# Embedding phase of a fused token-mixing kernel: row writes on two queues, patches ahead of weights, a later wait in the first attention

## Chip, cores and metric

One core of one Trainium2 chip runs the whole program. The metric is the device time of one execution in microseconds (us), as the median of repeated runs. The engines are named as the profile names them: PE (TensorE matmul), PEld (its weight load), ACT (ScalarE), DVE (VectorE), POOL (GpSimd) and SP (SyncE); a q behind a name (SPq) is that engine's queue of instructions that issue DMAs.

## What is computed

Thirty-two images and thirty-two texts become 32 sequences of 114 tokens (1 class token, 36 image patches, 77 words) of width 256, which then pass through attention, a routed expert layer, a second attention and a quantised feed-forward layer. Only the embedding and the start of the first attention are touched here.

```python
patches = x.reshape(bsz, C, G, P, G, P).transpose(0, 2, 4, 1, 3, 5).reshape(bsz, 36, 768)
proj = jnp.einsum('bnk,dk->bnd', patches, W) + b
h = jnp.concatenate([cls, proj], axis=1) + pos_embedding      # (32, 37, 256)
h = jnp.concatenate([h, take(embeddings, x_txt, axis=0)], axis=1)   # (32, 114, 256)
h = h + attn0(layernorm(h))     # 16 heads of 16, causal, with biases
h = h + ffn0(layernorm(h))      # 4 of 64 experts
h = h + attn1(layernorm(h))     # 16 heads of 64
h = h + ffn1(layernorm(h))      # fake-quantised SwiGLU
```

## The kernel before

The hidden state H stays in SBUF for the whole program: token position on the partitions, batch and width behind. Phases follow one another, each a block that all engines leave together: the embedding (`embed`, its block opens at L1873), the first attention, a short scaling of weights, the experts, the second attention, the last layer. Attention runs in 16 slots of two batches (a Pair) each.

In `embed` the 36 x 32 patch vectors are nine tiles of 128 (NT = 9). A tile has six matmul steps of 128 x 256 in f32 (TOK_K = 6, L1928), which the records show as twelve matmuls. Four PSUM buffers take the products; DVE adds the position table and writes a row tile of 128 x 256 (L1965). A row tile holds four groups of 32 rows (P // B = 4), and each group goes to its place in H by one DMA of 32 KB, so there are 36 of them: L1905 for tile 0 (each lands on one partition of H: token positions 33 to 36 of all batches) and L1907 for tiles 1 to 8 (each lands on partitions 1 to 32 of one batch; tile n carries batches 4(n-1) to 4(n-1)+3).

SP's program in `embed`, in order: the indices (L1876), the embedding weight W (L1877), patch tiles 0 and 1 (L1880), the attention biases (L1884), the position table and its addend (L1885, L1886), then patch tiles 2 to 8 with the raw weights of the first attention and of the hash between them (L1891: a_o behind patch 2, a_v behind 3, a_qk behind 4, f_hash behind 5), three bias rows (L1894, each behind a step of DVE), three small constants (L1896), the class token (L1899), and then the 36 row writes, tile by tile, each tile behind DVE's count rows_done. At the end (L1910) SP waits until every one of these transfers has landed, and only then does the block close.

POOL issues twelve gathers of word rows (L317). ACT makes bf16 high halves of the raw weights in chunks of up to 768 columns (L1942; seven chunks: two of a_o, one of a_v, three of a_qk, one of f_hash), and copies a small table, iota, from PSUM at the end (L1944). DVE makes the low halves (L1969): one chunk after each row tile, from tile 0 on, each behind ACT's chunk.

In the first attention, DVE's slot (`slot16`) begins with the moments of the next pair (L341) and ends with the low halves of q and k (L860) and the residual of the slot before, which the first slot does not have. The arrays E that hold its scores lie in the memory of f1_x, in columns 0 to 3647; in `embed` the nine patch tiles lie there, and row tiles have an array of their own, tok_rows.

Of the kernel before, what the change touches and what calls it, by code (L numbers as in the profile page):

```python
# [5 lines left out]
ALU = mybir.AluOpType  # L6
# [358 lines left out]

def attention(nc, name, H, c, w, HD, sb, psum, sem, final=None, late=None, room=None, words=None):

# [118 lines left out]
    with block:  # L486
# [334 lines left out]
        def _(dve):  # L821
# [95 lines left out]
            def slot16(p):  # L917
                moments(p)
                largest(p, 0)
                aggregate(p)  # L920
                subtract(p, 0)
                rows(p)
                low_half(p, "oT", 0)
                inverse(p, 3, back=True)
                low_half(p, "oT", 1)
                largest(p, 1)
                subtract(p, 1)
                residual(p, 0)
# [12 lines left out]
                inverse(p, 2)  # L941
                subtract(p, 3)
                low_half(p, "qk", 2)
                low_half(p, "qk", 3)
                residual(p, 1)

            def slot64(p):
# [819 lines left out]
def program(nc, t, out):  # L1767

    with ExitStack() as whole:
# [26 lines left out]
        with ExitStack() as s3:  # L1796
# [6 lines left out]
            with ExitStack() as s2:  # L1803
# [5 lines left out]
                with ExitStack() as s1:  # L1809
# [4 lines left out]
                    idx = f1["dT"][0:NTXT].rearrange("p a n -> p (a n)").bitcast(I32)[:, 0:B]  # L1814
                    words_late = [sem(f"words_late{k}") for k in range(2)]
                    with ExitStack() as s0:
                        embed(nc, t, H, c, made, plain, split, f1, a0, idx, EARLY,
                              opened(s0, nc.sbuf_tensor), opened(s0, nc.psum_tensor), sem)
                    with ExitStack() as s0:
                        attention(nc, "a0_", H, c, a0, 16, opened(s0, nc.sbuf_tensor), opened(s0, nc.psum_tensor),  # L1820
                                  opened(s0, nc.semaphore),
                                  late={"split_src": t["f0_late"], "split": f0_late, "look_src": t["a1_late"], "range": a1["range"]},
                                  room=f1["x"][:].rearrange("p b d -> p (b d)"),
                                  words=(words_late, lambda pool, b: gather_words(pool, t, H, idx, b)))
                with ExitStack() as s0:
# [13 lines left out]

def embed(nc, t, H, c, made, plain, split, f1, a0, idx, early, sb, psum, sem):  # L1840

# [4 lines left out]
    add = sb("tok_add", [P, 2, D], F32)  # L1846
    rows = sb("tok_rows", [P, NT, D], F32)
# [6 lines left out]
    idx_in, W_in, pos_in, words_in, tokens_in, plain_in = (sem(n) for n in (  # L1854
        "idx_in", "W_in", "pos_in", "words_in", "tokens_in", "plain_in"))
    patches_in = [sem(f"patches_in{k}") for k in range(NT)]
    pos_done, proj_done, rows_done, iota_done = sem("pos_done"), sem("proj_done"), sem("rows_done"), sem("iota_done")
# [13 lines left out]
    chunks = [(w, a, min(a + CHUNK, w[0].shape[1])) for w in weights for a in range(0, w[0].shape[1], CHUNK)]  # L1871

    with nc.Block() as block:  # L1873
        @block.sync
        def _(sp):
            sp.dma_start(idx, t["idx"]).then_inc(idx_in, 16)  # L1876
            sp.dma_start(W[:], t["tok_W"]).then_inc(W_in, 16)  # L1877

            def patch(n):
                sp.dma_start(patches[:, n].rearrange("p k n -> p (k n)"), t["patches"][n]).then_inc(patches_in[n], 16)  # L1880
# [19 lines left out]
            for n in range(NT):  # L1900
                sp.wait_ge(rows_done, n + 1)
                for k in range(P // B):
                    src = rows[k * B:(k + 1) * B, n, :]
                    if n == 0:
                        sp.dma_start(H[1 + B + k:2 + B + k, :, :], src).then_inc(tokens_in, 16)  # L1905
                    else:
                        sp.dma_start(H[1:1 + B, (n - 1) * (P // B) + k, :], src).then_inc(tokens_in, 16)  # L1907
# [13 lines left out]
        def _(pe):  # L1921
            pe.wait_ge(W_in, 16)
            for n in range(NT):
                pe.wait_ge(patches_in[n], 16)
                if n >= 4:
                    pe.wait_ge(rows_done, n - 3)
                for k in range(TOK_K):
                    m = pe.matmul(ps[n % 4][:, 0:D], patches[:, n, k, :], W[:, k, :], start=(k == 0), stop=(k == TOK_K - 1))  # L1928
                m.then_inc(proj_done, 1)
# [17 lines left out]
        def _(dve):  # L1947
# [13 lines left out]
            dve.wait_ge(pos_done, 2)  # L1961
            for n in range(max(NT, len(chunks))):
                if n < NT:
                    dve.wait_ge(proj_done, n + 1)
                    dve.tensor_tensor(rows[:, n, :], ps[n % 4][:, 0:D], pos[:, min(n, 1), :], ALU.add).then_inc(rows_done, 1)  # L1965
# [78 lines left out]
```

## Time and profile before

| | |
|---|---|
| Median of three runs | 1483.31 us (1483.31 to 1484.26) |
| Time of the execution that was profiled | 1483.18 us |
| Span of its trace | 1481.2 us |
| Busy share of the span: PE, PEld, DVE, ACT, POOL | 93%, 80%, 71%, 66%, 32% |
| First two slices of 40 (37 us each), PE busy in tenths | 7, 5 |
| Same slices, DMA busy in tenths | 9, 1 |

The profile page gives totals over the span, a coarse time line in 40 slices, the costliest groups of instructions and the DMA issues. Where a stage is a few per cent of the span, as here, the page only says where to look; what binds inside the stage is read from the time line, the waits and tables of narrow windows.

### The profile page before, as it was taken

How to read it: one execution, taken by the hardware profiler on the slowest of the kernel's cores; microseconds unless marked ns; L12 is line 12 of the kernel's file. 1: busy time of each engine (PE TensorE's matmuls, PEld its weight loads, DVE VectorE, ACT ScalarE, POOL GpSimd, SP SyncE). 2: the span in 40 equal slices, each digit the busy share in tenths (PEclk: the TensorE clock that was granted, in tenths of full speed). 3: DMA queues.
4: the chain of work that ended last, by engine and by line, in shares of the span. 5: the costliest groups of instructions: out<-in, count | busy, mean ns of one | idle time of the engine just before them, and what ended most of it. 6: DMA issues, size and time to landing. Idle time of an engine off the chain costs nothing. (4 is left out here: it accounts for less than half of the span.)

```text
span 1481.2 us, 40575 instructions
## 1 busy us (share of the span) xinstructions
PE 1377.8 (93%) x14490; PEld 1180.1 (80%) x14490; DVE 1045.6 (71%) x2357; ACT 984.7 (66%) x3470; POOL 473.8 (32%) x534
## 2 busy tenths in 40 slices
PE   7599999999489999999998899999999999985878
PEld 5488888887389999999997688888888888864755
DVE  2488888887477787878774566766776677655976
ACT  2399999998257455444554767777777677763964
POOL 3155555444211112121210222222232223234945
PEclk9799999999799999999999999999999999997965
DMA  9111111000200000000000000000000000000012
GB/s 233 41 39 37 37 37 37 28 28 1 77 8 15 7 14 7 14 7 14 14 0 2 2 2 0 0 0 0 0 0 0 0 0 0 0 2 1 0 31 71
DMA packets 17853, 29.93 MB, mean 20 GB/s; under 512 B 3816, under 2 KB 8648, under 8 KB 17672
## 3 DMA queue, kind: packets, MB, share of 16 engines
q1 hardware_dynamic: 16264, 26.72, 6.2%
q0 software_dynamic: 1536, 2.53, 0.6%
q8 instruction: 30, 0.49, 0.1%
q14 instruction: 23, 0.19, 0.0%
HBM read 24.27 MB, written 3.74 MB: 19 GB/s over the span
## 5 line engine op out<-in xcount | busy, mean ns | idle before, releaser
L1199 ACT ACTIVATE f_silu<-f_psD 128x228 f32<-128x228 f32 x256 | 92.3, 361 | 176.6 <-PE f_psD L277 175.3
L787 POOL TENSOR_TENSOR a_E<-a_E,a_rinv 114x912 f32<-114x912 f32 x64 | 109.4, 1711 | 283.8 <-DVE a_rinv L840 283.8
L826 DVE TENSOR_REDUCE a_rmax<-a_psS 114x8 f32<-114x912 f32 x128 | 141.5, 1106 | 73.5 <-PE a_psS L519 70.7
L714 ACT ACTIVATE a_E<-a_E,a_exp_scale 114x114 f32<-114x114 f32 x512 | 191.6, 383 | 0.5 <-DVE a_E L832 0.5
L860 DVE TENSOR_TENSOR a_qkT_low<-a_psM,a_qkT_high 128x456 f16<-128x456 f32 (+1 forms) x192 | 118.6, 625 | 63.2 <-ACT a_qkT_high L680 53.0
L1329 DVE TENSOR_TENSOR f_hid<-f_silu,f_psW 128x228 f32<-128x228 f32 x256 | 99.5, 389 | 85.2 <-ACT f_silu L1199 68.2
L787 POOL TENSOR_TENSOR f_x<-f_x,a_rinv 114x912 f32<-114x912 f32 x64 | 108.8, 1711 | 118.3 <-DVE a_rinv L840 118.3
L714 ACT ACTIVATE f_x<-f_x 114x114 f32<-114x114 f32 x512 | 144.0, 288 | 0.0
L275 PE MATMUL f_psU<-f_late_high,f_hid_high 128*114 128x256 bf16 x512 | 142.2, 278 | 1.0 <-DVE H L1349 0.2
L277 PE MATMUL f_psU<-f_late_high,f_hid_low 128*114 128x256 bf16 x512 | 139.8, 273 | 0.0
L276 PE MATMUL f_psU<-f_late_low,f_hid_high 128*114 128x256 bf16 x512 | 139.8, 273 | 0.0
L275 PE MATMUL a_psM<-a_xT_high,a_late_high 128*128 128x228 f16 x512 | 136.4, 267 | 3.6 <-DVE a_xT_low L860 3.6
L275 PE MATMUL f_psD<-f_xT_high,f_late_high 128*128 128x228 bf16 x512 | 135.5, 265 | 3.4 <-ACT f_wT L1184 2.1
L277 PE MATMUL a_psM<-a_xT_high,a_late_low 128*128 128x228 f16 x512 | 135.0, 264 | 0.0
L276 PE MATMUL a_psM<-a_xT_low,a_late_high 128*128 128x228 f16 x512 | 134.9, 263 | 0.0
L277 PE MATMUL f_psD<-f_xT_high,f_late_low 128*128 128x228 bf16 x512 | 134.5, 263 | 0.0
L276 PE MATMUL f_psD<-f_xT_low,f_late_high 128*128 128x228 bf16 x512 | 134.3, 262 | 0.0
L706 ACT ACTIVATE a_pT<-a_psT 114x912 f32<-114x912 f32 x128 | 118.2, 923 | 20.7 <-PE a_psT L531 20.4
L680 ACT ACTIVATE a_qkT_high<-a_psM 128x456 f16<-128x456 f32 (+1 forms) x160 | 85.7, 548 | 68.7 <-PE a_psM L277 62.6
L860 DVE TENSOR_TENSOR a_oT_low<-a_psM,a_oT_high 128x228 bf16<-128x228 f32 (+1 forms) x128 | 64.3, 503 | 66.8 <-ACT a_oT_high L698 57.9
L581 PE MATMUL a_psM<-a_pT,a_v 114*32 114x114 f32 (+1 forms) x2048 | 103.0, 268 | 5.2 <-ACT a_pT L706 5.2
L1192 ACT ACTIVATE f_hid_high<-f_hid 128x228 bf16<-128x228 f32 x256 | 98.6, 385 | 6.6 <-DVE f_hid L1329 6.5
(255 smaller groups left out, 4268.6 us busy)
## 6 DMA issues: line engine op xcount, KB each, us to landing
a_next_piece<-f_late_dram SPq DMA_DIRECT2D x16, 256.0 KB, 2.8
a_after_piece<-a_late_dram SPq DMA_DIRECT2D x16, 256.0 KB, 3.0
f_next_piece<-a_late_dram SPq DMA_DIRECT2D x16, 256.0 KB, 2.7
out_dram<-H SPq DMA_DIRECT2D x32, 114.0 KB
f_x<-patches_dram SPq DMA_DIRECT2D x9, 384.0 KB, 10.3
H<-tok_rows SPq DMA_DIRECT2D x36, 32.0 KB, 4.6
raw_a_qk<-a_qk_dram SPq DMA_DIRECT2D x1, 1024.0 KB, 13.9
tok_W<-tok_W_dram SPq DMA_DIRECT2D x1, 768.0 KB, 4.6
```

Of the source, the lines that this page charges most:

```text
L275: pe.matmul(out, ah, bh, start=start, stop=False, skip_group_check=True)
L276: pe.matmul(out, ah, bl, start=False, stop=False, skip_group_check=True)
L277: return pe.matmul(out, al, bh, start=False, stop=stop, skip_group_check=True)
L581: m = pe.matmul(bank[g * ROW:(g + 1) * ROW, b * S:(b + 1) * S], v[q.p0 % 2][d // 2][0:S, HPT * tile + row // ROW, :], pT[d % 2][0:S, 4 * e ...
L706: act.activation(pT[d % 2][0:S], psT[0:S, :, 0:S], ACT.Copy).then_inc(pT_done, 1)
L714: m = act.activation(E[d][0:S, n, :], E[d][0:S, n, :], ACT.Exp, scale=scale, accum_out=rsum[d][0:S, n:n + 1])
L787: pool.tensor_tensor(E[d][0:S], E[d][0:S], rinv[d][0:S, :].unsqueeze(2).to_broadcast([S, 8, S]), ALU.mult).then_inc(scaled, 1)
L826: dve.tensor_reduce(rmax[d % 2][0:S, :], psS[0:S, :, 0:S], AX.X, ALU.max).then_inc(max_done, 1)
L860: dve.tensor_tensor(low, bank[:, 0:width], high, ALU.subtract).then_inc(copied[k], 1)
L1192: act.activation(hid2[j % 4][0][:].rearrange("p s k -> p (s k)"), hid[j % 2][:].rearrange("p s k -> p (s k)"), ACT.Copy).then_inc(hid_high, 1)
L1199: act.activation(act_s[j % 2][:].rearrange("p s k -> p (s k)"), psD[j % 2][:, 0:PAIR], ACT.Silu).then_inc(silu_done, 1)
L1329: dve.tensor_tensor(hid[j % 2][:].rearrange("p s k -> p (s k)"), act_s[k][:].rearrange("p s k -> p (s k)"), psW[k][:, 0:PAIR], ALU.mult).t ...
```

## The change

- The 36 row writes are split: SP issues groups 0 and 2 of each tile, ACT groups 1 and 3, each behind the same rows_done count. ACT's two issues of tile n come ahead of its conversions that are due after tile n.
- SP loads all nine patch tiles first and the four raw weights behind them. W comes in two halves, with patch tile 0 between them; PE starts on the first half and waits for the second ahead of the fourth step of tile 0.
- The weight conversions are due two a tile after row tiles 5 to 8, on ACT and on DVE: a_o's two after tile 5, a_v and the first of a_qk after 6, the other two of a_qk after 7, f_hash after 8.
- Row tiles and patch tiles share f1_x. Patch tiles 4 to 8 now lie in its first columns, 0 to 3 behind them; row tiles 0 to 4 fill the end, and 5 to 8 the room of patch tiles 0 and 1. The array tok_rows is gone.
- At its end SP waits for the landing of row tiles 0 and 1 only (all that pairs 0 and 1 read). For tiles 2 to 8 DVE waits at the end of the first slot of the first attention, by seven semaphore waits.

```diff
@@ attention, DVE's slot16
                 residual(p, 1)
+                if p.first:
+                    for tile_in in landed[2:]:
+                        dve.wait_ge(tile_in, 16 * (1 + P // B))
@@ embed
-    patches = spare[:, 0:NT * TOK_K * P].rearrange("p (t k n) -> p t k n", k=TOK_K, n=P)
+    def patches(n):
+        a = (n - 4) * tile if n >= 4 else (NT - 4 + n) * tile
+        return spare[:, a:a + tile].rearrange("p (k n) -> p k n", n=P)
+    def rows(n):
+        a = NT * tile + n * D if n < 5 else (NT - 4) * tile + (n - 5) * D
+        return spare[:, a:a + D]
...
+    def write_rows(eng, n, odd):
+        eng.wait_ge(rows_done, n + 1)
+        for k in range(odd, P // B, 2):
+            src = rows(n)[k * B:(k + 1) * B, :]
+            dst = H[1 + B + k:2 + B + k, :, :] if n == 0 else H[1:1 + B, (n - 1) * (P // B) + k, :]
+            eng.dma_start(dst, src).then_inc(landed[n], 16)
+    def after(n):
+        return chunks[2 * (n - 5):2 * (n - 4)] if n >= 5 else []
@@ SP
-            sp.dma_start(W[:], t["tok_W"]).then_inc(W_in, 16)
+            sp.dma_start(W[:, 0:half], t["tok_W"][:, 0:half]).then_inc(W_in[0], 16)
             patch(0)
+            sp.dma_start(W[:, half:], t["tok_W"][:, half:]).then_inc(W_in[1], 16)
             patch(1)
...
             for n in range(2, NT):
                 patch(n)
-                if n - 2 < len(weights):
-                    src, raw, _, raw_in = weights[n - 2]
-                    sp.dma_start(raw[:], src).then_inc(raw_in, 16)
+            for src, raw, _, raw_in in weights:
+                sp.dma_start(raw[:], src).then_inc(raw_in, 16)
...
             for n in range(NT):
-                sp.wait_ge(rows_done, n + 1)
-                for k in range(P // B):
...
+                write_rows(sp, n, 0)
...
-            sp.wait_ge(tokens_in, 16 * (1 + NT * (P // B)))
+            sp.wait_ge(tokens_in, 16)
+            for n in range(2):
+                sp.wait_ge(landed[n], 16 * (1 + P // B))
@@ PE
                 for k in range(TOK_K):
+                    if n == 0 and k == half:
+                        pe.wait_ge(W_in[1], 16)
@@ ACT
-            for (src, raw, flat, raw_in), a, b in chunks:
-                act.wait_ge(raw_in, 16)
-                act.activation(flat[0][:, a:b], raw[:, a:b], ACT.Copy).then_inc(high_done, 1)
+            for n in range(NT):
+                write_rows(act, n, 1)
+                for (src, raw, flat, raw_in), a, b in after(n):
+                    act.wait_ge(raw_in, 16)
+                    act.activation(flat[0][:, a:b], raw[:, a:b], ACT.Copy).then_inc(high_done, 1)
@@ DVE
-            for n in range(max(NT, len(chunks))):
-                if n < NT:
-                    dve.wait_ge(proj_done, n + 1)
-                    dve.tensor_tensor(rows[:, n, :], ...).then_inc(rows_done, 1)
-                if n < len(chunks):
-                    (src, raw, flat, _), a, b = chunks[n]
-                    dve.wait_ge(high_done, n + 1)
+            highs = 0
+            for n in range(NT):
+                dve.wait_ge(proj_done, n + 1)
+                dve.tensor_tensor(rows(n), ps[n % 4][:, 0:D], pos[:, min(n, 1), :], ALU.add).then_inc(rows_done, 1)
+                for (src, raw, flat, _), a, b in after(n):
+                    highs += 1
+                    dve.wait_ge(high_done, highs)
                     dve.tensor_tensor(flat[1][:, a:b], raw[:, a:b], flat[0][:, a:b], ALU.subtract)
```

## Rows read from the trace of the kernel before

**Rows 1.** Table by stretch, 34 to 50 us; busy time per engine, clock, DMA.
```profile
34.00:36.00 2.00, 0.72 (x4) 0.29 (x2) 0.42 (x1) 0.22 (x1) 0.00 (x0) 1.00 0.29 67
40.00:42.00 2.00, 0.00 (x0) 0.00 (x0) 0.00 (x0) 0.00 (x0) 0.00 (x0) 0.50 0.18 49
48.00:50.00 2.00, 1.02 (x4) 0.67 (x4) 0.88 (x2) 0.00 (x0) 0.00 (x0) 0.50 0.94 331
```
**Rows 2.** Time line of SP's queue, 0 to 50 us; start, length, line, count.
```profile
20.39 2.49 SPq L1905 DMA_DIRECT2D H<-tok_rows  x4
22.93 21.12 SPq L1907 DMA_DIRECT2D H<-tok_rows  x32
45.80 0.33 SPq L128 DMA_DIRECT2D a_next_piece<-f_late_dram  x1
```
**Rows 3.** What SP's queue waited for, 20 to 46 us; total, times, longest.
```profile
SPq L1907 <- DVE tok_rows L1965: 1.7, 4, 0.6
SPq L1910 <- DMA H<-tok_rows: 1.3, 1, 1.3
```
**Rows 4.** Instructions on the tile tok_rows; duration in ns, min/median/max.
```profile
L1907 SPq DMA_DIRECT2D H<-tok_rows x32: 588/591/1470, 22.9 to 43.4; - x32
```
**Rows 5.** Time line of PE, 6 to 36 us; start, length, count, wait.
```profile
7.01 15.10 PE L1928 MATMUL tok_ps<-tok_W,f_x 128*128 128x256 f32 x60 [7.01 <-DMA f_x<-patches_dram]
31.50 2.86 PE L1928 MATMUL tok_ps<-tok_W,f_x 128*128 128x256 f32 x12 [1.05 <-DMA f_x<-patches_dram]
```
**Rows 6.** Time line of DVE, 9 to 36 us: position table, row tiles 0, 2, 3, 8.
```profile
10.48 0.41 DVE L1960 TENSOR_TENSOR tok_pos<-tok_pos,tok_add 32x256 f32<-32x256 f32 x1
11.86 0.42 DVE L1965 TENSOR_TENSOR tok_rows<-tok_ps,tok_pos 128x256 f32<-128x256 f32 x1 [0.97 <-PE tok_ps L1928]
16.96 0.42 DVE L1965 TENSOR_TENSOR tok_rows<-tok_ps,tok_pos 128x256 f32<-128x256 f32 x1 [0.97 <-PE tok_ps L1928]
19.55 0.42 DVE L1965 TENSOR_TENSOR tok_rows<-tok_ps,tok_pos 128x256 f32<-128x256 f32 x1 [1.57 <-PE tok_ps L1928]
34.39 0.42 DVE L1965 TENSOR_TENSOR tok_rows<-tok_ps,tok_pos 128x256 f32<-128x256 f32 x1 [3.49 <-PE tok_ps L1928]
```
**Rows 7.** DMA issues by stretch: size, us to landing; issued at 1.30, 7.41 and 9.89.
```profile
tok_W<-tok_W_dram SPq DMA_DIRECT2D x1, 768.0 KB, 4.6
raw_a_qk<-a_qk_dram SPq DMA_DIRECT2D x1, 1024.0 KB, 13.9
f_x<-patches_dram SPq DMA_DIRECT2D x1, 384.0 KB, 21.6
```
**Rows 8.** Table by stretch, 24 to 28 us, columns as in the first group.
```profile
24.00:26.00 2.00, 2.00 (x11) 1.74 (x10) 1.05 (x3) 0.00 (x0) 0.00 (x0) 1.00 1.22 285
26.00:28.00 2.00, 2.00 (x11) 1.77 (x10) 0.43 (x2) 0.00 (x0) 0.00 (x0) 1.00 1.38 45
```
**Rows 9.** Instructions on raw_a_qk, raw_a_o, raw_a_v, f_hash_high; duration in ns, min/median/max.
```profile
L1942 ACT ACTIVATE a_qk_high<-raw_a_qk x3: 613/827/842, 21.3 to 22.8; 128x768 bf16<-128x768 f32 x2, 128x512 bf16<-128x512 f32 x1
L1969 DVE TENSOR_TENSOR a_qk_low<-raw_a_qk,a_qk_high x3: 681/949/958, 22.2 to 25.6; 128x768 bf16<-128x768 f32 x2, 128x512 bf16<-128x512 f32 x1
L1969 DVE TENSOR_TENSOR a_o_low<-raw_a_o,a_o_high x2: 414/686/959, 14.4 to 15.6; 128x768 bf16<-128x768 f32 x1, 128x256 bf16<-128x256 f32 x1
L1942 ACT ACTIVATE a_v_high<-raw_a_v x1: 629/629/629, 15.7 to 15.7; 128x512 bf16<-128x512 f32 x1
L1942 ACT ACTIVATE f_hash_high<-raw_f_hash x1: 239/239/239, 23.3 to 23.3; 128x64 bf16<-128x64 f32 x1
L1969 DVE TENSOR_TENSOR f_hash_low<-raw_f_hash,f_hash_high x1: 214/214/214, 28.2 to 28.2; 128x64 bf16<-128x64 f32 x1
```
**Rows 10.** Time line, start of the first attention and DVE around its second slot.
```profile
45.84 0.75 DVE L341 BATCH_NORM_STATS2 a_stats<-H 114x6 f32<-114x256 f32 x2 [11.03 <-PEq L1873]
48.94 1.02 PE L549 MATMUL a_psM<-ident,a_xn 114*128 114x114 f32 x4 [14.22 <-DVE a_xn L362]
80.07 1.11 DVE L826 TENSOR_REDUCE a_rmax<-a_psS 114x8 f32<-114x912 f32 x1 [0.66 <-PE a_psS L519]
```

More of the change, by code:

```diff
@@ L363, in rows, with attention @@
                                      self.rstd[0:S, s:s + 1].to_broadcast([S, D]), ALU.subtract, ALU.mult).then_inc(ready, 1)
-def attention(nc, name, H, c, w, HD, sb, psum, sem, final=None, late=None, room=None, words=None):
+def attention(nc, name, H, c, w, HD, sb, psum, sem, final=None, late=None, room=None, words=None, landed=()):
     ident, identb, mask = c["ident"], c["identb"], c["mask"]
@@ L1815, in program @@
                     words_late = [sem(f"words_late{k}") for k in range(2)]
+                    landed = [sem(f"landed{k}") for k in range((NIMG - 1) * B // P)]
                     with ExitStack() as s0:
-                        embed(nc, t, H, c, made, plain, split, f1, a0, idx, EARLY,
+                        embed(nc, t, H, c, made, plain, split, f1, a0, idx, EARLY, landed,
                               opened(s0, nc.sbuf_tensor), opened(s0, nc.psum_tensor), sem)
@@ L1823, in program @@
                                   room=f1["x"][:].rearrange("p b d -> p (b d)"),
-                                  words=(words_late, lambda pool, b: gather_words(pool, t, H, idx, b)))
+                                  words=(words_late, lambda pool, b: gather_words(pool, t, H, idx, b)), landed=landed)
                 with ExitStack() as s0:
@@ L1837, in program, with embed @@
                       opened(s0, nc.semaphore))
-def embed(nc, t, H, c, made, plain, split, f1, a0, idx, early, sb, psum, sem):
+def embed(nc, t, H, c, made, plain, split, f1, a0, idx, early, landed, sb, psum, sem):
     NT = (NIMG - 1) * B // P
@@ L1846, in embed @@
     add = sb("tok_add", [P, 2, D], F32)
-    rows = sb("tok_rows", [P, NT, D], F32)
+    half = TOK_K // 2
     tri = sb("tri", [EXPERTS, EXPERTS], F32)
     spare = f1["x"][:].rearrange("p b d -> p (b d)")
-    patches = spare[:, 0:NT * TOK_K * P].rearrange("p (t k n) -> p t k n", k=TOK_K, n=P)
+    tile = TOK_K * P
+    def patches(n):
[4 more added lines that the diff above has]
+        return spare[:, a:a + D]
     ps = [psum(f"tok_ps{k}", [P, 512], F32) for k in range(4)]
     psI = psum("tok_psI", [P, EXPERTS], F32)
-    idx_in, W_in, pos_in, words_in, tokens_in, plain_in = (sem(n) for n in (
-        "idx_in", "W_in", "pos_in", "words_in", "tokens_in", "plain_in"))
-    patches_in = [sem(f"patches_in{k}") for k in range(NT)]
+    idx_in, pos_in, words_in, tokens_in, plain_in = (sem(n) for n in (
+        "idx_in", "pos_in", "words_in", "tokens_in", "plain_in"))
+    W_in = [sem(f"W_in{k}") for k in range(2)]
     pos_done, proj_done, rows_done, iota_done = sem("pos_done"), sem("proj_done"), sem("rows_done"), sem("iota_done")
@@ L1876, in _ @@
             sp.dma_start(idx, t["idx"]).then_inc(idx_in, 16)
-            sp.dma_start(W[:], t["tok_W"]).then_inc(W_in, 16)
+            sp.dma_start(W[:, 0:half], t["tok_W"][:, 0:half]).then_inc(W_in[0], 16)
             def patch(n):
-                sp.dma_start(patches[:, n].rearrange("p k n -> p (k n)"), t["patches"][n]).then_inc(patches_in[n], 16)
+                sp.dma_start(patches(n).rearrange("p k n -> p (k n)"), t["patches"][n]).then_inc(landed[n], 16)
             patch(0)
+            sp.dma_start(W[:, half:], t["tok_W"][:, half:]).then_inc(W_in[1], 16)
             patch(1)
@@ L1900, in _ @@
             for n in range(NT):
-                sp.wait_ge(rows_done, n + 1)
-                for k in range(P // B):
[L1903 to L1907, printed above, removed]
+                write_rows(sp, n, 0)
             sp.wait_ge(plain_in, 16 * len(plain))
             sp.wait_ge(bias_rows, 48)
-            sp.wait_ge(tokens_in, 16 * (1 + NT * (P // B)))
+            sp.wait_ge(tokens_in, 16)
+            for n in range(2):
+                sp.wait_ge(landed[n], 16 * (1 + P // B))
         @block.gpsimd
@@ L1921, in _ @@
         def _(pe):
-            pe.wait_ge(W_in, 16)
+            pe.wait_ge(W_in[0], 16)
             for n in range(NT):
-                pe.wait_ge(patches_in[n], 16)
+                pe.wait_ge(landed[n], 16)
                 if n >= 4:
@@ L1927, in _ @@
                 for k in range(TOK_K):
-                    m = pe.matmul(ps[n % 4][:, 0:D], patches[:, n, k, :], W[:, k, :], start=(k == 0), stop=(k == TOK_K - 1))
+                    if n == 0 and k == half:
+                        pe.wait_ge(W_in[1], 16)
+                    m = pe.matmul(ps[n % 4][:, 0:D], patches(n)[:, k, :], W[:, k, :], start=(k == 0), stop=(k == TOK_K - 1))
                 m.then_inc(proj_done, 1)
@@ L1961, in _ @@
             dve.wait_ge(pos_done, 2)
-            for n in range(max(NT, len(chunks))):
-                if n < NT:
-                    dve.wait_ge(proj_done, n + 1)
-                    dve.tensor_tensor(rows[:, n, :], ps[n % 4][:, 0:D], pos[:, min(n, 1), :], ALU.add).then_inc(rows_done, 1)
-                if n < len(chunks):
-                    (src, raw, flat, _), a, b = chunks[n]
-                    dve.wait_ge(high_done, n + 1)
+            highs = 0
[5 more added lines that the diff above has]
+                    dve.wait_ge(high_done, highs)
                     dve.tensor_tensor(flat[1][:, a:b], raw[:, a:b], flat[0][:, a:b], ALU.subtract)
```

## The prediction

> **What bounds the kernel now.** The page says that PE is busy for 93% of the span, so I first looked for the stretch where it is not: the coarse time line has PE at 5 tenths in its second slice. The table of narrow windows shows the hole. PE stops just after 34 us and is empty until 48 us, and the granted clock goes from 1.00 to 0.50 meanwhile [rows 1]. Next I asked who works in that hole. The time line of SP's queue answers: it issues row writes, four from 20.39 us and thirty-two from 22.93 us to 44.05 us, and the first instruction of the attention stands at 45.80 us [rows 2]. The 32 issues follow each other every 21.12 / 32 = 0.66 us. The waits of that queue confirm that it is bound by its own issuing: over 32 issues it waited 1.7 us for DVE's rows, and only at the end 1.3 us for the last landing [rows 3]. The instruction itself takes 0.59 us [rows 4]. Row tile 8, the last, had been started by DVE at 34.39 us [rows 6], so 45.80 - 34.81 = 11 us pass with all rows computed, while SP hands them out. Every engine stands before the attention, so this time is on the path.
>
> **The change, part by part.** I follow three paths to the block's new end; the latest one counts.
>
> *PE and the row tiles.* PE starts at 7.01 us, when patch tile 0 has landed [rows 5]. W alone, 768 KB, has landed at 1.30 + 4.6 = 5.9 us [rows 7]. In the new order 768 KB are half of W and patch tile 0, so PE starts at about 5.9 to 6.0, 1.0 us earlier; the second half of W stands where patch 0 stood (6.9 us), while the three steps before it take over 2 us. Row tile 0 came at 11.86 - 7.01 = 4.85 us after PE's start [rows 5, 6], so it is ready at 10.8; the position table is ready at 10.48 + 0.41 = 10.9. From tile to tile it is 19.55 - 16.96 = 2.59 us [rows 6]. By the tensors' shapes, patch tile 8 is preceded by 4,486 KB in the new order (W 768, eight tiles of 384, 646 of biases and tables) and ends at 4,870; a_qk now ends at 5,126 KB and lands at 7.41 + 13.9 = 21.3 us [rows 7]. All patches are there by 21.3, before PE wants the last (28.9). So PE, which now restarts at 31.50 for the last tile [rows 5], runs through: products at 10.8 + 2.59 n, tile 5 at 23.7, tile 8 at 31.5.
>
> *SP's issues.* SP reached the rows at 20.39; one more issue (half of W) makes 20.8. Half the rows, 18 x 0.66 = 11.9 us, ends at 32.7, if each row is there. This path is no longer the last.
>
> *Weights, ACT and DVE.* This is the path that takes over. Moved behind the patches, a_qk ends at 6,662 KB of 6,694. Today these 6,694 KB end with patch 8, which lands at 9.89 + 21.6 = 31.5 us [rows 7]. The bytes are nearly all moved by 26 us, but the rate then falls from 285 to 45 GB/s while the DMA engines' share stays over 1 [rows 8], so the last loads trickle in. a_qk takes that place: T = 31.2 us. Bounds: 26 if the trickle goes elsewhere; 33 if ACT's row writes, about 12 x 32 KB by then, delay it by their bytes at about 300 GB/s and the trickle grows. I take 31.2, the nearest row.
>
> ACT has never issued a DMA in this trace, so the price c of one issue on ACT is unknown. Bounds by SP's row writes: 0.59 to 1.47 us [rows 4]; cheaper than 0.59 can't be excluded. I take 0.66, the pitch of SP's identical writes. With the durations of conversions and row additions [rows 6, 9] (high half 0.84 us for 768 columns, 0.61 for 512; low half 0.95 and 0.68; row tile 0.42):
> - tile 5 done 24.1; ACT issues 2c; a_o's first high 0.84, low 0.95, second low 0.41, row tile 6 0.42: 26.7 + 2c. ACT issues 2c, a_v high 0.63: ACT is free for a_qk at 27.4 + 4c = 30.0, before T.
> - From T: first a_qk high 0.84, low 0.95, row tile 7 0.42, two issues 2c, second high 0.84, its low 0.95, third low 0.68, row tile 8 0.42, two issues 2c, f_hash high 0.24 and low 0.21: T + 5.55 + 4c = T + 8.2 = 39.4 us.
>
> DVE is what holds rows 7 and 8 back here: behind its wait for ACT's conversion stand its next row tiles, and behind these both issuing queues and ACT's next conversions. PE isn't held: its buffers wait only for row tile 4.
>
> *End of the block.* Today the last landing is 45.35 (1.3 us of wait behind 44.05) and the attention starts at 45.80, 0.45 later [rows 2, 3]. The landing wait falls away, since the tiles 0 and 1 have long landed. New start: 39.4 + 0.45 = 39.85, a gain of 5.95 us.
>
> *Behind it.* The gain must live until the end. PE stays idle from 31.9 to about 43.0 (3.1 us from the attention's first instruction to its first matmul, as now [rows 10]), a stop of 11 us in place of 14; today the clock stands at 0.50 from 40 us on, long before PE's next work [rows 1]. So the attention again begins at 0.50 and nothing is won or lost there, give or take 1 us of the moment at which the clock rises. DVE's seven new waits stand at the end of the first slot, some 30 us after the start; their rows have landed about 2 us after 39. Behind them on DVE stand the second slot's moments, and behind these 0.66 us in which DVE waits for PE anyway [rows 10]. Price: zero, up to 0.7 us if each check costs 0.1. Waiting behind DVE there are only POOL's root for the next pair and later scores. If a row were late, the whole slot would stop; nothing shows that. The shared memory of patches and rows costs nothing: scores lie in columns up to 3647, rows from 3840 up.
>
> **A rule that speaks against it.** The 36 issues cost 36 x 0.66 = 24 us of SP [rows 2], which is what the change halves. The Trainium skill (DMA: Bandwidth & Descriptors, section Issuing engines are not separate DMA queues) holds that several issuers save only sequencer time, "which is usually small relative to the DMA itself"; by that the gain would be near zero, but in these rows the issuing is the larger part. A second rule is rival 2's.
>
> **The rivals.**
> 1. *The trickle spares a_qk.* The slow stretch after 26 us [rows 8] may come from the small transfers behind the loads, two of whose 32 KB one-partition row writes now leave early on ACT. With T below 30.0, ACT binds: 32.9 + 8c = 38.2, start 38.6, gain 7.2: 1476.1 us; with c at 0.45 down to 1474.5. Against: the same three bias rows and constants still follow at once.
> 2. *The two queues take turns.* If issues of SP and ACT exclude each other, c doubles to 1.18 where both issue the same tile; end 32.9 + 8c = 42.3, start 42.8, gain 3.0: 1480.3 us. For: one SP row write took 1.47 us against a median of 0.59 [rows 4]. The Trainium skill (Perfetto Trace Analysis, section DMA Instruction — HWDGE (DVE, Sync)) describes a generator that a sequencer locks for its exclusive use; by that rule this rival would be the forecast.
> 3. *Slower: ACT becomes the bound.* ACT's 18 issues stand in its one program, from row tile 0 at 11.3 on, with 8.8 us of conversions and row additions in the chain: end 20.1 + 18c once 2c exceeds the 2.59 us of a tile. From c = 1.40 on the gain is gone; at 1.65, a little over the longest SP issue [rows 4], the attention starts at 50.3, 4.5 us later than now: 1487.8 us. Against: only the longest issue lies there, the median is 0.59.
> 4. *The end stays on transfers.* The change doesn't do what it says, because a_qk itself lands late: ACT's row writes get a share of each DMA engine ahead of it and hit the same few partitions. T = 35 gives start 43.7, gain 2.1: 1481.2 us. For: 45 GB/s in the trickle [rows 8].
>
> **How the numbers follow.** The profiled execution took 1483.18 us, 0.13 below the median, with 2.0 us around its span of 1481.2; I take the gain from the median: 1483.31 - 5.95 = 1477.4 us (span 1475.2). A measurement can tell about 0.2%, 3.0 us. Chances: forecast 0.60, rival 1 0.12, rival 2 0.13, rival 3 0.05, rival 4 0.10. Faster by over 0.2% (below 1480.3): forecast, rival 1, half of rival 2 and a quarter of rival 4, 0.81. Slower: 0.05. Between: 0.14. The range runs from rival 1's low end, 1474.5, over rival 2 to rival 4's 1481.2; c's upper bound of 1.47 (rival 3) and a still later a_qk lie beyond it and are the part left out.
>
> **What would show it right or wrong.** In the new profile: PE's embedding matmuls in one piece from 6 to 31.5 us; row tile 8 on DVE at 37 to 38 us, ended by ACT's a_qk conversion and not by PE; a_qk's conversion on ACT waiting for DMA until about 31; ACT's issues 0.6 to 0.7 us each; the attention's first instruction at 39 to 41 us; no DVE wait for DMA around the end of the first slot; the same length from there to the end (1435.4 us). I am wrong if the row tiles are held by ACT's issue time, if a_qk lands far from 31, or if the later stages stretch.

## The result and the profile after

| | before | after |
|---|---|---|
| Median of 20 runs each, us | 1483.88 (1482.64 to 1485.35) | 1480.93 (1477.25 to 1483.58) |
| Profiled execution / its span, us | 1483.18 / 1481.2 | 1481.21 / 1479.2 |
| First instruction of the attention on DVE, us | 45.84 | 43.60 |
| From there to the end of the span, us | 1435.4 | 1435.6 |

The ratio is 0.998, interval 0.9974 to 0.9986: 2.95 us less where 5.95 were forecast. The change is a gain, of half the size. In the profiled pair the attention starts 45.84 - 43.60 = 2.24 us earlier and then lasts as long as before, so the missing part was lost in the embedding. The time line of the new kernel, from SP, ACT, DVE and PE between 5 and 76 us, shows where (start, length, engine, line, operation, count, and in brackets the idle time before with what ended it; a q behind an engine marks issues of DMAs; the row tiles and patches both bear the name f_x now):

```profile
6.02 25.30 PE L1950 MATMUL tok_ps<-tok_W,f_x 128*128 128x256 f32 x108 [6.02 <-DMA f_x<-patches_dram]
...
9.74 0.49 SPq L1915 DMA_DIRECT2D raw_a_qk<-a_qk_dram  x1
12.47 0.42 DVE L1989 TENSOR_TENSOR f_x<-tok_ps,tok_pos 128x256 f32<-128x256 f32 x1
12.93 12.30 ACTq L1891 DMA_DIRECT2D H<-f_x  x12
23.55 18.91 SPq L1891 DMA_DIRECT2D H<-f_x  x18
...
28.96 0.42 DVE L1989 TENSOR_TENSOR f_x<-tok_ps,tok_pos 128x256 f32<-128x256 f32 x1
29.41 1.19 ACTq L1891 DMA_DIRECT2D H<-f_x  x2
30.65 0.63 ACT L1966 ACTIVATE a_v_high<-raw_a_v 128x512 bf16<-128x512 f32 x1 [2.62 <-issue]
34.82 0.84 ACT L1966 ACTIVATE a_qk_high<-raw_a_qk 128x768 bf16<-128x768 f32 x1 [3.54 <-DMA raw_a_qk<-a_qk_dram]
35.69 0.96 DVE L1993 TENSOR_TENSOR a_qk_low<-raw_a_qk,a_qk_high 128x768 bf16<-128x768 f32 x1 [3.69 <-ACT a_qk_high L1966]
36.57 0.42 DVE L1989 TENSOR_TENSOR f_x<-tok_ps,tok_pos 128x256 f32<-128x256 f32 x1
...
40.85 0.42 DVE L1989 TENSOR_TENSOR f_x<-tok_ps,tok_pos 128x256 f32<-128x256 f32 x1
41.30 1.43 ACTq L1891 DMA_DIRECT2D H<-f_x  x2
...
43.07 0.22 DVE L1993 TENSOR_TENSOR f_hash_low<-raw_f_hash,f_hash_high 128x64 bf16<-128x64 f32 x1 [1.80 <-ACT f_hash_high L1966]
43.60 0.75 DVE L341 BATCH_NORM_STATS2 a_stats<-H 114x6 f32<-114x256 f32 x2 [0.31 <-PEq L1897]
...
73.79 1.34 DVE L860 TENSOR_TENSOR a_qkT_low<-a_psM,a_qkT_high 128x456 bf16<-128x456 f32 x2
75.04 0.74 DVE L341 BATCH_NORM_STATS2 a_stats<-H 114x6 f32 x2
```

PE's 108 matmuls of the embedding now stand in one piece, where before it stopped twice, for 0.30 us and for 1.05 [rows 5]. ACT is idle for 3.54 us ahead of a_qk's first conversion, at 34.82, and what ends that idle time is the landing of a_qk. Row tile 7 (36.57) and row tile 8 (40.85) come behind it on DVE, long after PE has made their products; the last conversion ends at 43.29, and 0.31 us later the attention begins. Behind the first slot, 73.79 + 1.34 = 75.13: the moments of the next slot follow without idle time, so the seven late waits cost nothing there.

The DMA issue of a_qk, size and time to landing:

```profile
raw_a_qk<-a_qk_dram SPq DMA_DIRECT2D x1, 1024.0 KB, 25.1
```

9.74 + 25.1 = 34.8 us, where the prediction had 31.2. The instructions on line 1891, the row writes of both engines (ns, min/median/max, and first and last start):

```profile
L1891 ACTq DMA_DIRECT2D H<-f_x x18: 535/612/866, 12.9 to 41.9; - x18
L1891 SPq DMA_DIRECT2D H<-f_x x18: 529/592/1449, 23.5 to 41.9; - x18
```

An issue on ACT costs what one on SP costs, 0.61 against 0.59 us, and SP's own median is that of before [rows 4]. Last the table by stretch, columns as in [rows 1], of the time ahead of a_qk's landing:

```profile
16.00:18.00 2.00, 2.00 (x11) 1.74 (x11) 0.24 (x1) 0.00 (x0) 1.70 (x2) 1.00 1.04 344
18.00:20.00 2.00, 2.00 (x11) 1.77 (x10) 0.42 (x1) 0.00 (x0) 1.02 (x2) 1.00 1.13 184
20.00:22.00 2.00, 2.00 (x11) 1.77 (x10) 0.42 (x1) 0.00 (x0) 0.00 (x0) 1.00 1.04 218
22.00:24.00 2.00, 2.00 (x11) 1.77 (x10) 0.42 (x1) 0.00 (x0) 0.00 (x0) 1.00 1.02 311
...
28.00:30.00 2.00, 2.00 (x11) 1.77 (x10) 1.38 (x3) 0.02 (x1) 0.00 (x0) 1.00 1.20 201
30.00:32.00 2.00, 1.68 (x9) 1.10 (x7) 0.69 (x1) 0.63 (x1) 0.00 (x0) 1.00 1.21 57
```

While the DMA engines are as busy as before (last but one column over 1), what they move falls from 344 to 184 GB/s between 18 and 20 us and is back over 300 only from 22 on. The loads then end in a trickle (57 GB/s) as they did before [rows 8], but some 4 us later.

### The profile page after: what moved, and what is told of

Its sections match the earlier page's. It is cut to its first block and busy times, and to the rows that moved or that the text cites. A ratio compares the mean times of both kernels' runs of the same rounds, so it can differ in the third digit from the quotient of the medians.

```text
span 1479.2 us, 40580 instructions
## 1 busy us (share of the span) xinstructions
PE 1375.9 (93%) x14490; PEld 1179.5 (80%) x14490; DVE 1046.2 (71%) x2357; ACT 983.9 (67%) x3470; POOL 473.2 (32%) x534
## 5 line engine op out<-in xcount | busy, mean ns | idle before, releaser
L787 POOL TENSOR_TENSOR a_E<-a_E,a_rinv 114x912 f32<-114x912 f32 x64 | 109.3, 1710 | 284.0 <-DVE a_rinv L840 284.0
L787 POOL TENSOR_TENSOR f_x<-f_x,a_rinv 114x912 f32<-114x912 f32 x64 | 108.7, 1709 | 118.4 <-DVE a_rinv L840 118.4
## 6 DMA issues: line engine op xcount, KB each, us to landing
raw_a_qk<-a_qk_dram SPq DMA_DIRECT2D x1, 1024.0 KB, 25.1
```

What stands on the lines that cost most here:

```text
L787: pool.tensor_tensor(E[d][0:S], E[d][0:S], rinv[d][0:S, :].unsqueeze(2).to_broadcast([S, 8, S]), ALU.mult).then_inc(scaled, 1)
```

## The experiments

What had to be explained is a_qk's landing. The expectations name the theories by letters. **A**: ACT's row writes, which leave from 13 us on, delay the loads still in flight; **A1** is its narrower form, that only writes onto one partition do so (the class token on partition 0, the four groups of row tile 0 on 33 to 36); **A2** the wider one, that any row write costs its bytes. **B**: the new order of the loads, with the small transfers right behind a_qk, does it alone. A landing is always issue plus time to landing of a_qk, read from the one profiled execution of each kernel. The times are medians beside runs of the kernel before on the same chip; behind them stands the ratio with its 95% interval, which need not be the quotient of the two medians.

**1. All row writes back on SP.** Against the changed kernel:

```diff
-        for k in range(odd, P // B, 2):
+        for k in range(P // B):
...
-                write_rows(act, n, 1)
```

> The changed kernel with ACT's eighteen row writes given back to SP; load order, conversions and the late wait stay. In the changed kernel a_qk's first conversion began at T = 34.8 us, where 31.2 was forecast, and the attention at 43.6. Theory A (ACT's row writes run on the DMA engines beside the loads and delay a_qk): T falls to 31 to 32 us. Theory B (a_qk is late because it is now the last load, with the small transfers right behind it, whoever writes the rows): T stays at 34 to 35. By either, SP's 36 issues of 0.66 us from about 21 us on end no earlier than 45, and the attention starts at 45 to 48 us: within 1% of the kernel before, 1482 to 1486.

1484.03 against 1484.37 us, ratio 0.9992 (0.9982 to 1.0001). a_qk lands at 9.17 + 20.8 = 30.0; the time line agrees:

```profile
30.04 2.10 ACT L1965 ACTIVATE a_qk_high<-raw_a_qk 128x768 bf16<-128x768 f32 x3 [6.17 <-DMA raw_a_qk<-a_qk_dram]
```

B falls: in the same order of loads a_qk comes 4.8 us earlier once ACT writes nothing. The attention starts at 46.62, with SP's 36 issues from 19.27 to 45.9. So without the second queue the rest of the change (order, late conversions, late wait) gains nothing that can be told.

**2. The five one-partition writes later.** SP issues the class token and all of row tile 0 only after a_qk has landed; ACT keeps tiles 1 to 8.

```diff
+            for n in range(1, 7):
+                write_rows(sp, n, 0)
+            sp.wait_ge(weights[2][3], 16)
             sp.wait_ge(pos_done, 2)
             sp.dma_start(H[0:1, :, :], pos[0:B, 2, :]).then_inc(tokens_in, 16)
-            for n in range(NT):
+            write_rows(sp, 0, 0)
+            write_rows(sp, 0, 1)
+            for n in range(7, NT):
                 write_rows(sp, n, 0)
...
-                write_rows(act, n, 1)
+                if n > 0:
+                    write_rows(act, n, 1)
```

> The changed kernel, with the five writes that each land on one partition of H (the class token and the four of row tile 0) issued by SP only after a_qk has landed, between row tiles 6 and 7; ACT writes its half of tiles 1 to 8. Theory A1 (the one-partition writes are what holds the loads up, first ACT's two from tile 0 at 17 to 21 us, where the rate fell to 140 to 230 GB/s, then the others in the trickle): T falls from 34.8 to 29 to 31 us, and the attention starts at 38 to 40. Theory A2 (any row write costs its bytes): T falls by less than 1 us. Theory B (the bias rows and constants behind a_qk): T unchanged.

1478.08 against 1484.37 us, 0.9955 (0.9939 to 0.9972); a_qk at 9.06 + 19.3 = 28.4, the attention at 39.59. A1 holds: ACT's sixteen ordinary row writes (32 partitions each) are still there, and a_qk lands even before it does in experiment 1. The class token's write shows how long such writes can take. It was issued at 30.42, after the loads, with the four others behind it:

```profile
H<-tok_pos SPq DMA_DIRECT2D x1, 32.0 KB, 7.5
```

7.5 us for 32 KB; the four others, issued behind it, were in flight at the same time, so it is 7.5 us for up to 160 KB. The four ordinary row writes that SP issues from 33.6 us on, two by two, land after 1.9 us each. The Trainium skill (SBUF — State Buffer, section Door 1: The DMA port swizzle) states that partitions 0 to 3 and 32 to 35 share one port and that a transfer to partitions 0 to 3 reached 27.6 GB/s. By the Trainium skill four of the five writes (partitions 0, 33, 34, 35) use one port, and their 128 KB would take an estimated 4.7 us there, of the 7.5 measured. That the port is the cause was not tried here.

**3. All rows ahead of all conversions**, on ACT and on DVE, to see whether a_qk's landing is what holds rows 7 and 8 back:

```diff
                 write_rows(act, n, 1)
+            for n in range(NT):
                 for (src, raw, flat, raw_in), a, b in after(n):
```

(and the same line on DVE, behind the row tiles)

> The changed kernel with ACT's and DVE's conversions all behind the nine row tiles instead of between tiles 5 to 8. My chain of the prediction (rows 7 and 8 stand behind a_qk's conversions on DVE, ACT's next conversions behind the row issues) says: after a_qk lands there remain 0.84 + 0.84 + 0.61 of high halves, the last low half 0.68 and f_hash 0.24 + 0.21, about 3.4 us, in place of T + 8.2; with T at 34.8 the attention starts at 38.7 us, 4.9 earlier than in the changed kernel, about 1476. Rival: the chain is not what counts, the end stays within 1 us of 43.6. T itself may move, as the rows of tiles 6 to 8 now run beside a_qk.

1476.17 against 1484.37 us, 0.9941 (0.9924 to 0.9957). a_qk still lands late, at 33.9 (ACT comes to it at 34.40, behind a_o and a_v), but only the conversions stand behind it, and the attention starts at 38.38:

```profile
38.38 0.75 DVE L341 BATCH_NORM_STATS2 a_stats<-H 114x6 f32<-114x256 f32 x2 [0.31 <-PEq L1897]
```

So the chain from the landing through rows 7 and 8 and ACT's issues is what set the end, as the prediction had it: of the 5.2 us that the start gains, the earlier landing explains only 0.9.

**4. The old order of loads**, with all else of the change kept:

```diff
-            for src, raw, _, raw_in in weights:
-                sp.dma_start(raw[:], src).then_inc(raw_in, 16)
+                if n - 2 < len(weights):
+                    src, raw, _, raw_in = weights[n - 2]
+                    sp.dma_start(raw[:], src).then_inc(raw_in, 16)
```

> The changed kernel with the load order of the kernel before (a_o, a_v, a_qk, f_hash between the patch tiles), rows by two queues and two conversions a tile as in the change. The weights then land long before tile 5, and patch tile 8 is the last load. If its landing stays where it was (31.5 us), row tile 8 comes at 34.4 to 34.8, the last issues and f_hash end by 37, the attention starts at 37 to 37.5: about 1475. If ACT's row writes delay the loads whatever their order (theory A), patch tile 8 lands at 34 to 35 and the start is at 40 to 41: about 1478.5. Theory B expects patch 8 at 31 to 32 or a little later.

1484.05 against 1484.37 us, 1.0 (0.9991 to 1.001); the attention starts at 46.08. All expectations (37 to 41) missed. PE's time line shows why:

```profile
5.81 15.27 PE L1951 MATMUL tok_ps<-tok_W,f_x 128*128 128x256 f32 x60 [5.81 <-DMA f_x<-patches_dram]
25.54 12.99 PE L1951 MATMUL tok_ps<-tok_W,f_x 128*128 128x256 f32 x48 [4.45 <-DMA f_x<-patches_dram]
```

In the old order it is patch 5 that comes late; PE stops for 4.45 us, and its granted clock is then 0.50 (seen in the stretch from 26 to 28 us; 1.00 before the stop). That ACT's writes of row tile 0 are behind this too is shown for the kernel before, in experiment 12. The use of the new order, then, is that the loads which come late are weights, which are wanted later than patches.

**5. The kernel before with two queues and nothing else**: its own order of loads, its one conversion a tile, all waits at the end of the block; ACT issues groups 1 and 3 of each tile.

```diff
-                for k in range(P // B):
-                    src = rows[k * B:(k + 1) * B, n, :]
...
+                write_rows(sp, n, 0)
...
+                write_rows(act, n, 1)
```

> The kernel before with one part of the change: groups 1 and 3 of each row tile issued by ACT (ahead of its one conversion a tile), all else as before, the landing wait of all 36 writes included. By the sequencer alone (half of SP's 24 us saved): row tile 8 at 34.4, its last issues at 36.2, landed at 38, the attention at 38.5 us, 7 us earlier than before. By the theory that ACT's writes of row tile 0, each on one partition, hold the loads up from 17 us on: with the old load order it is a patch tile that is late, PE stops and its clock falls, as in the run with the old load order (stop at 21.1 us, clock 0.50), and the attention starts at 44 to 47 us, within 0.2% of before.

1478.26 against 1483.68 us, 0.996 (0.9944 to 0.9975): this one part, 5.4 us, is worth more than the whole change by the medians, though the two intervals just touch (the change has 0.9974 to 0.9986). The attention starts at 40.63, between the two expected places (38.5, and 44 to 47). PE stops here too, for 2.72 us:

```profile
24.70 12.19 PE L1929 MATMUL tok_ps<-tok_W,f_x 128*128 128x256 f32 x48 [2.72 <-DMA f_x<-patches_dram]
```

The Trainium skill's rule of the prediction (DMA: Bandwidth & Descriptors, section Issuing engines are not separate DMA queues), that several issuers save only sequencer time, agrees as far as it names what is saved; here that time was the larger part, and 5.4 us of it were gained.

**6. ACT issues tile 0's two writes and nothing more**; SP has the other 34:

```diff
                 write_rows(sp, n, 0)
+                if n > 0:
+                    write_rows(sp, n, 1)
...
-                write_rows(act, n, 1)
+                if n == 0:
+                    write_rows(act, n, 1)
```

> The changed kernel with ACT issuing only the two one-partition writes of row tile 0 (groups 1 and 3), SP the other 34 row writes: the complement of the run that took the one-partition writes away. Landing of a_qk was 34.8 us in the changed kernel, 30.0 with all rows on SP, 28.4 without early one-partition writes. Theory A1 (one-partition writes): a_qk lands at 34 to 35 us though ACT writes almost nothing. Theory A2 (bytes of all of ACT's writes): 30 to 31 us. The attention's start is set by SP's 34 issues either way, 45 to 47 us; the time says little here.

1483.0 against 1483.68 us, 0.9994 (0.9985 to 1.0003). These two writes alone move a_qk from 30.0 (experiment 1) to 9.68 + 23.2 = 32.9, over the 30 to 31 of A2 and short of the 34 to 35 of A1, and the dip in the table by stretch is back:

```profile
18.00:20.00 2.00, 2.00 (x11) 1.77 (x10) 0.42 (x1) 0.00 (x0) 1.07 (x2) 1.00 1.11 177
```

**7. Tiles 0 and 8 all on SP, conversions redistributed**: ACT writes tiles 1 to 7 and converts a_o after tile 5, a_v after 6, a_qk and f_hash after 7; DVE's low halves stand one tile later.

```diff
+                if n in (0, NT - 1):
+                    write_rows(sp, n, 1)
...
-                write_rows(act, n, 1)
+                if 0 < n < NT - 1:
+                    write_rows(act, n, 1)
```

> A version built on the theory: all four one-partition writes of row tile 0 on SP, behind the loads; ACT writes groups 1 and 3 of tiles 1 to 7, SP all of tile 8; ACT's conversions after its issues of tiles 5 (a_o), 6 (a_v) and 7 (a_qk, f_hash), DVE's low halves one tile later (a_o after row tile 6, a_v after 7, a_qk and f_hash after 8), so that no row tile waits for a weight. By theory A1 a_qk lands at about 30 us, row tile 8 comes at 31.5 to 32, SP's last four issues end at 34.5, DVE's last low halves at 34.7 to 35.5, the attention starts at 35.2 to 36 us: 9.8 to 10.6 us earlier than before, 1473.5 to 1474.5 us against 1484. If a_qk still lands at 34 or later, DVE ends at 37.5 to 38 and the gain is 7 to 8 us.

1475.86 against 1483.68 us, 0.9948 (0.9935 to 0.9962). a_qk lands at 9.45 + 20.6 = 30.05: the ordinary writes on ACT, twelve of them issued by then, cost it nothing against experiment 1. The start, 37.44, is later than expected (35.2 to 36): SP's 22 issues now end last, at 36.74, and one of them took 2.13 us.

**8. The landing wait back at the end of the block**, no late waits on DVE:

```diff
-                if p.first:
-                    for tile_in in landed[2:]:
-                        dve.wait_ge(tile_in, 16 * (1 + P // B))
...
-            for n in range(2):
+            for n in range(NT):
```

> The changed kernel with the wait for all nine row tiles back at the end of the embedding block and none in the first attention. In the changed kernel the last row write was issued at about 42.4 us and landed 1.8 to 2.2 us later, while the block closed at 43.2. So the attention starts 1.3 to 1.8 us later, if nothing else moves: 1482 to 1483 against 1481 for the change. If the late wait is worth more, something behind it in the first slots must move too; if it is worth nothing, the time stays at 1481.

1481.98 against 1483.68 us, 0.9986 (0.9977 to 0.9996). The last conversion ends at 42.65 and the attention starts at 43.91, 1.26 us later, in place of 0.31. By these two profiles the late wait is worth 0.95 us at this place; the total times, whose intervals overlap, do not tell it apart.

**9. The changed kernel with only tile 0's two ACT writes moved to SP**: the smallest edit that takes the suspected cause away.

```diff
                 write_rows(sp, n, 0)
+                if n == 0:
+                    write_rows(sp, n, 1)
...
-                write_rows(act, n, 1)
+                if n > 0:
+                    write_rows(act, n, 1)
```

> The changed kernel with one edit: the two one-partition writes of row tile 0 that ACT issues go back to SP, behind the loads; ACT keeps its 16 writes of tiles 1 to 8, the conversions stay two a tile. If those two writes alone made a_qk land at 34.8 us, it now lands at 30 (as with all rows on SP) and the chain of the prediction, landing + 8.2 + 0.45, gives an attention start of 38.5 to 39.5 us (ACT may bind shortly after 30) and 1477 to 1478.5 against 1484: about the forecast. If ACT's other 16 writes also delay it, landing at 32 to 34, start 41 to 43, 1480 to 1481.

1477.35 against 1483.71 us, 0.9961 (0.9945 to 0.9976). DMA issue of a_qk:

```profile
raw_a_qk<-a_qk_dram SPq DMA_DIRECT2D x1, 1024.0 KB, 20.1
```

9.44 + 20.1 = 29.5, 5.3 us earlier than in the changed kernel. In the table by stretch the dip is gone, though ACT issues its writes of tiles 1 to 5 from 13.59 us on:

```profile
18.00:20.00 2.00, 2.00 (x11) 1.77 (x10) 0.42 (x1) 0.00 (x0) 1.08 (x2) 1.00 1.07 335
20.00:22.00 2.00, 2.00 (x12) 1.74 (x11) 0.42 (x1) 0.00 (x0) 0.00 (x0) 1.00 1.04 330
22.00:24.00 2.00, 2.00 (x11) 1.77 (x10) 0.42 (x1) 0.00 (x0) 0.00 (x0) 1.00 1.10 339
...
26.00:28.00 2.00, 2.00 (x11) 1.77 (x10) 1.63 (x3) 0.34 (x2) 0.00 (x0) 1.00 1.35 139
28.00:30.00 2.00, 2.00 (x11) 1.74 (x11) 0.33 (x1) 0.99 (x2) 0.00 (x0) 1.00 1.13 41
```

and the attention starts at

```profile
38.08 0.75 DVE L341 BATCH_NORM_STATS2 a_stats<-H 114x6 f32<-114x256 f32 x2 [0.31 <-PEq L1897]
```

So by the start of the attention two writes of 32 KB decide 5.5 of the 7.8 us that this kernel gains. SP profits too: it reaches the rows at 19.64 us, in the changed kernel at 23.55.

Of the 5.3 us, 0.3 lie ahead of these writes, in the later issue of a_qk (9.74 against 9.44). The dip explains a second part: (335 - 184) + (330 - 218) + (339 - 311) = 291 GB/s over 2 us are 582 KB, or 1.7 us at 335 GB/s. The rest lies mostly in the trickle, which here lasts from some 27 us (139 GB/s in the stretch before 28) to 29.5, in the changed kernel from some 30 us to 34.8.

**10. All four writes of tile 0 on ACT**, to see whether the cost grows with their number:

```diff
-                write_rows(sp, n, 0)
+                if n > 0:
+                    write_rows(sp, n, 0)
...
                 write_rows(act, n, 1)
+                if n == 0:
+                    write_rows(act, n, 0)
```

> The changed kernel with the suspected cost doubled: ACT issues all four one-partition writes of row tile 0, SP none of them. Two of them cost 34.8 - 30.0 = 4.8 us of a_qk's landing at most, and 2.9 where ACT wrote nothing else; by that theory four put it at 37 to 39 us and the attention starts at 45.5 to 48, no faster than the kernel before: 1483 to 1487. If the number of one-partition writes on ACT's queue does not matter, landing and start stay at 34 to 35 and 43 to 44, 1481.

1481.27 against 1483.71 us, 0.9984 (0.9974 to 0.9993). a_qk lands at 9.59 + 24.4 = 34.0, no later than with two; the theory's 37 to 39 missed, and the other case (34 to 35, the number does not matter) came. The dip is longer:

```profile
18.00:20.00 2.00, 2.00 (x11) 1.74 (x11) 0.42 (x1) 0.00 (x0) 0.97 (x1) 1.00 0.92 161
20.00:22.00 2.00, 2.00 (x11) 1.77 (x10) 0.10 (x1) 0.00 (x0) 0.00 (x0) 1.00 1.13 183
22.00:24.00 2.00, 2.00 (x11) 1.77 (x10) 0.33 (x1) 0.00 (x0) 0.00 (x0) 1.00 1.03 224
```

but the trickle is shorter, from some 31 to 34.0 us. SP then has one such write left, the class token, behind the loads, in place of three. Why four are no worse than two is not settled.

**11. Experiments 7 and 9 joined**: tile 0 on SP, ACT issues tiles 1 to 8 with tile 8's behind its last conversion, and the conversions as in experiment 7.

```diff
+                if 0 < n < NT - 1:
+                    write_rows(act, n, 1)
+                for (src, raw, flat, raw_in), a, b in {5: chunks[0:2], 6: chunks[2:3], 7: chunks[3:]}.get(n, []):
...
+            write_rows(act, NT - 1, 1)
```

> A version with both mends: row tile 0 on SP alone, ACT writing half of tiles 1 to 8 (its issues of tile 8 behind its last conversion), conversions placed so that no row tile waits for a weight. Against the earlier reordered version SP has two issues less, and SP's queue was what ended last there (36.7 us; attention at 37.4). So a_qk at 30, DVE done by 34.5, ACT's last issue at 34.5, SP's at 35.5, the attention at 35.9 to 36.5 us. By the start alone that is 1474 against 1484; the reordered version started 8.4 us early and gained 7.8, since the granted clock fell to 0.50 for some 6 us of its first slots, so 1474 to 1476.

1474.8 against 1483.71 us, 0.994 (0.9926 to 0.9953), start at 36.31, as expected, though a_qk came at 9.51 + 21.5 = 31.0 in place of 30. It has the lowest median of the kernels here, 8.9 us less than before and three times the gain of the change; its interval overlaps those of experiments 3 and 7.

```profile
36.31 0.75 DVE L341 BATCH_NORM_STATS2 a_stats<-H 114x6 f32<-114x256 f32 x2 [0.39 <-PEq L1897]
```

**12. Experiment 5 with tile 0 all on SP**, to see whether the same cure serves the old order:

```diff
                 write_rows(sp, n, 0)
+                if n == 0:
+                    write_rows(sp, n, 1)
...
-                write_rows(act, n, 1)
+                if n > 0:
+                    write_rows(act, n, 1)
```

> The kernel before with rows by two queues, and row tile 0 on SP alone; load order, one conversion a tile and the landing wait as before. With two one-partition writes on ACT, this order had patch tile 5 late: PE stood from 22.0 to 24.7 us and ran at a lower clock after, and the attention began at 40.6. If the one-partition writes did that, PE now runs as in the kernel before (stop of 0.3 us, last patch at 31.5), row tile 8 is at 34.4 to 35, the last writes land at 38 to 38.5, and the attention starts at 38.5 to 39: about 1477. If not, it stays at 40.6 and 1478.3.

1479.24 against 1483.71 us, 0.997 (0.9957 to 0.9983); start at 40.96, against 38.5 to 39 expected. Half of it came: PE's stop of 2.72 us shrinks to 0.25 (its third line is the last patch, late as it was before [rows 5]):

```profile
6.91 15.97 PE L1931 MATMUL tok_ps<-tok_W,f_x 128*128 128x256 f32 x60 [6.91 <-DMA f_x<-patches_dram]
23.13 8.04 PE L1931 MATMUL tok_ps<-tok_W,f_x 128*128 128x256 f32 x36 [0.25 <-DMA f_x<-patches_dram]
32.72 2.86 PE L1931 MATMUL tok_ps<-tok_W,f_x 128*128 128x256 f32 x12 [1.55 <-DMA f_x<-patches_dram]
```

But the landing wait at the end, which this kernel has in its block, took what was won (row tile 8 starts on DVE at 35.62 us, in experiment 5 at 36.92). What SP's queue waited for (total, times, longest):

```profile
SPq L1913 <- DMA H<-tok_rows: 3.2, 1, 3.2
```

In experiment 5 it is 1.6 us. Which write lands last can't be read, since one semaphore counts them all.

## Why the prediction came out as it did

- **What bounds the kernel**: right. The row issues on SP stood on the path; two queues alone gained 5.4 us (experiment 5).
- **PE and the row tiles**: right where it mattered. One piece from 6.02 to 31.3 us, tile 5 ready at 23.58 (23.7 forecast). Row tile 0 came at 12.47 in place of 10.9, but no later step waited for that.
- **c, the price of an issue on ACT, 0.66 us**: right, 0.60 (1.19 us for two) to 0.72 (1.43 us for the last two). Rivals 2 and 3 needed 1.18 and 1.40, and neither is borne out. The rule behind rival 2, of the Trainium skill (Perfetto Trace Analysis, section DMA Instruction — HWDGE (DVE, Sync)), that a sequencer locks the generator for itself, shows no doubling in these durations.
- **T = 31.2 us, the landing of a_qk: the step that failed.** It was taken from the trickle of before, "the nearest row", with 33 as the worst case by ACT's bytes. It landed at 34.8. The runs show a cause that is not the bytes: ACT's ordinary writes cost nothing (30.05 against 30.0, experiments 7 and 1), while with the two that land on one partition each it comes 5.3 us later (34.8 against 29.5, experiment 9). In all ten profiles of the new order of loads the landing is at 32.9 to 34.8 where ACT issues them early, and at 28.4 to 31.0 where it does not. Rival 4 is what happened, with its T of 35, its start of 43.7 (43.60 measured) and its time of 1481.2 (1480.93); of its two reasons, the writes onto single partitions are shown to be it, ACT's mere share of the engines is not. Whether it is that each has one partition, or that these are partitions 33 to 36, no run separates. Rival 1 had the same two writes in view and gave them the wrong sign: it let them relieve the end of the trickle by leaving early.
- **The chain T + 8.2**: right, 34.82 to 43.29 is 8.47. ACT was free for a_qk at 31.28 (30.0 forecast), since a_o too landed late, at 8.72 + 18.1 = 26.8. Experiment 3, which takes rows 7 and 8 out of the chain, starts at 38.38.
- **The end of the block**: 0.31 us in place of 0.45; the late wait cost nothing in its slot and is worth 0.95 us (experiment 8).
- **SP's issues**: reached the rows at 23.55, not 20.8, since the small loads ahead of them took 2.32 and 2.77 us to issue. The prediction had no term for this either: with tile 0's two writes moved from ACT to SP these two issues take 1.71 and 1.53 us, and SP is at the rows by 19.64 (experiment 9). Covered here by the chain behind a_qk; in experiment 7 SP did become the last.
- **Behind it**: the length is right, 1435.6 us from the start to the end against 1435.4, and the granted clock is 0.50 over the first 8 us in both.

The sum by these terms: 5.95 - 3.62 (T) - 0.27 (chain) + 0.14 (end) = 2.20, against 2.24 in the profiled pair. With the two writes on SP the kernel takes 1477.35 us, the forecast's own 1477.4; the start is then 38.08, though, and the length behind it 1434.9, so that this agreement is in part luck: T is 29.5 there, and ACT comes free from a_v's conversion just as a_qk lands (29.01 + 0.63), at the edge of rival 1.

## What to carry to other kernels

Before work of a second queue is put beside a stream of loads, ask on how many partitions each of its transfers lands: writes over 32 partitions were free here, while two onto one partition each held back the last load by 3 to 5 us. Keep such writes behind the loads, in the queue that issued these, if nothing waits at once for their landing (experiment 12 won nothing by it), and take the landing of a load that becomes the last one with a bound that includes them. When several edits go together, time the one that the argument rests on by itself: here its median gained more alone than all of them.

## What the runs showed of the hardware beyond that

- Such writes lower the rate of the whole stream (344 to 184 GB/s) while the busy share of the DMA engines doesn't fall (1.04, then 1.13); the share alone hides it.
- In most of these profiles TensorE's granted clock has a second dip in the first slots of the attention, some 16 to 36 us after its start. The mean there differs by run: 1.00 (no dip) after the change, 0.91 before it and in experiment 9, 0.83 in experiment 7. The lengths from the start to the end go with it: 1434.9 to 1436.5 us at 0.91 or 1.00, 1436.7 to 1438.1 at 0.83. So some 1.5 us of an earlier start may not arrive; what decides between the levels was not tried. Nor did the missing dip shorten the changed kernel against the one before: at 75.39 us PE there waits 1.51 us for a product of POOL (L787).
- The runs of the changed kernel spread over 6.3 us, those of the kernel before over 2.7. The cause was not tried either; the landing behind the dip, on which the start now hangs, is the first place to look.
